# Masks as squares on ScalarE, both layer normalizations on GpSimd, hW copied out with its bias by VectorE

### What is the reference?

```python
h = relu(layernorm(x))
# relational sum; adj is 0 or 1 here, relations 2 to 40 are empty
vals = (h @ W_loop.T + b_loop) * sigmoid((h @ W_loop.T) @ Wg_loop.T + bg_loop)
x = x + relu(swap(adj == 1) @ vals)
h = relu(layernorm(x))
hW = h @ W_w.T + W_b
e = (hW @ Q_w.T + Q_b) @ swap(hW @ K_w.T + K_b) / sqrt(128)
e = leaky_relu(e, 0.2);  e = where(adj == 0, -1e9, e)
x = x + relu(softmax(e) @ hW)
```

### What does the change do?

Both masks are made by ScalarE as squares: adj squared is the one-hot of 1, and (adj - 1) squared is the mask of 0, where adj is 0 or 1. Their row sums, added, are the check, in place of a square of its own. GpSimd computes the negated mean and applies both normalizations, as (x + (-mean)) * rstd, four passes each. hW leaves PSUM by a VectorE add with its bias row, and the bias matmuls ahead of the hW products go; the products now wait until the hW before has been copied out. In the second pass (not run here) the masks are made exactly. GpSimd's order in a slot is first normalization, attention add, second normalization.

```diff
@@ GpSimd @@
-        def mask(pool, S, j, g):
-                pool.tensor_scalar(masked[r][:, :], adj[g % RING][:, :], 0.0, None, ALU.is_equal)
-        def one_hot(pool, S, j, g):
-                pool.tensor_scalar(onehot[r][:, :], adj[g % RING][:, :], 1.0, None, ALU.is_equal)
...
-        def inverse_deviation(pool, S, j, g, k):
+        def normalize(pool, S, j, g, k, tile, out):
...
-                pool.tensor_scalar(var_eps[k][:, :], mv[k][:, :, 1], EPS, None, ALU.add)\
+                pool.tensor_scalar(var_eps[k][:, :], mv[k][:, :, 1], EPS, 1.0, ALU.add, ALU.mult)\
                     .then_inc(S[f"var_eps{k}"], 1)
+                pool.tensor_scalar(neg_mean[k][:, :], mv[k][:, :, 0], -1.0, 0.0, ALU.mult, ALU.add)\
+                    .then_inc(S[f"neg_mean{k}"], 1)
                 pool.wait_ge(S[f"var_eps{k}"], lin(j, g, plus=1))
                 pool.tensor_tensor(rstd[k][:, :], var_eps[k][:, :], minus_half[:, :], ALU.pow)\
                     .then_inc(S[f"rstd{k}"], 1)
...
+                for b in range(PER):
+                    ins = pool.tensor_scalar(graph(out[g % 2], b), graph(tile[g % RING], b), neg_mean[k][:, b:b + 1],
+                                             rstd[k][:, b:b + 1], ALU.add, ALU.mult)
+                ins.then_inc(S[f"xn{k}"], 1)
 
         def pool_slot(pool, S, j, c):
-            mask(pool, S, j, c)
-            one_hot(pool, S, j, c + 1)
-            inverse_deviation(pool, S, j, c + 2, 0)
-            inverse_deviation(pool, S, j, c, 1)
+            normalize(pool, S, j, c + 2, 0, x, xn0)
             if not is_last(j, c - 3):
                 add_attention(pool, S, j, c - 3)
+            normalize(pool, S, j, c, 1, x1, xn1)
@@ ScalarE @@
-        def count_plain(act, S, j, g):
-                nc.scalar.activation(counted_out[:, :], adj[g % RING][:, :], ACT.Square, bias=minus_half[:, 0:1],
-                                     accum_out=at).then_inc(S["counted"], 1)
-        def hw_to_sbuf(act, S, j, g):
-                nc.scalar.activation(hW[r][:, :, :], hg_view[:, :, 0:D + 1], ACT.Copy).then_inc(S["hwS"], 1)
+        def one_hot(act, S, j, g, exact=False):
...
+                    nc.scalar.activation(onehot[g % 2][:, :], adj[g % RING][:, :], ACT.Square,
+                                         accum_out=sum_at(0, j, g)).then_inc(S["onehot"], 1)
+        def mask(act, S, j, g, exact=False):
...
+                    nc.scalar.activation(masked[g % 2][:, :], adj[g % RING][:, :], ACT.Square, bias=minus_one[:, 0:1],
+                                         accum_out=sum_at(1, j, g)).then_inc(S["masked"], 1)
@@ scalar_slot @@
             v_to_sbuf(act, S, j, c - 1)
-            count_plain(act, S, j, c - 1)
-            hw_to_sbuf(act, S, j, c - 1)
+            mask(act, S, j, c, exact)
             pT_to_sbuf(act, S, j, c - 2)
+            one_hot(act, S, j, c + 1, exact)
@@ VectorE @@
+        def hw_to_sbuf(dve, S, j, g):
...
+                dve.wait_ge(S["hw"], lin(j, g, plus=1))
+                wait(dve, S, "pv", lin(j, g, plus=-1))
+                nc.vector.tensor_tensor(hW[r][:, :, :], hg_view[:, :, 0:D + 1],
+                                        rows[:, 2 * D:3 * D + 1].unsqueeze(1).to_broadcast([128, PER, D + 1]), ALU.add)\
+                    .then_inc(S["hwS"], 1)
@@ vector_slot @@
-            if ends(j, c, 1):
-                second_norm(dve, S, j, c - 1)
-                scores_to_logits(dve, S, j, c - 2)
-            else:
-                scores_to_logits(dve, S, j, c - 2)
-                second_norm(dve, S, j, c - 1)
+            scores_to_logits(dve, S, j, c - 2)
             gated_values(dve, S, j, c)
             first_norm_stats(dve, S, j, c + 2)
             residual(dve, S, j, c, extra)
             invert_sums(dve, S, j, c - 2)
             second_norm_stats(dve, S, j, c)
-            first_norm(dve, S, j, c + 2)
+            hw_to_sbuf(dve, S, j, c - 1)
@@ hw_product, TensorE @@
+                wait(pe, S, "hwS", lin(j, g))
                 for b in range(PER):
-                    if b % 2 == 0:
-                        nc.tensor.matmul(hg_view[:, b:b + 2, 0:D + 1], spread[:, :], twice(parts[:, 2 * D:3 * D + 1]),
-                                         start=True, stop=False)
-                    ins = nc.tensor.matmul(hg_view[:, b, 0:D + 1], graph(h1T[r], b), w_hw[:, :], start=False,
-                                           stop=b % 2 == 1)
+                    ins = nc.tensor.matmul(hg_view[:, b, 0:D + 1], graph(h1T[r], b), w_hw[:, :], start=True, stop=True)
```

More of the change, by code:

```diff
@@ L23 @@
 SPREAD = 32
-PLAIN_SUM = 0.25 * W
-CONSTANTS = 7
+PLAIN_SUM = 1.0 * W
+CONSTANTS = 8
 NAMES = (
     "stats0 rstd0 xn0 h0_turned h0T hg tanh vals onehot agg x1 stats1 rstd1 xn1 h1_turned h1T v vT hw hwS "
-    "masked scores logits p p_turned pT pv rinv att y counted bn0 bn1 var_eps0 var_eps1 steep extra att_half y_half"
+    "masked scores logits p p_turned pT pv rinv att y bn0 bn1 neg_mean0 neg_mean1 off_one off_zero var_eps0 var_eps1 steep extra att_half y_half"
 ).split()
@@ L163, in build @@
         var_eps = [sb(f"var_eps{k}", [128, PER]) for k in two]
+        neg_mean = [sb(f"neg_mean{k}", [128, PER]) for k in two]
         rstd = [sb(f"rstd{k}", [128, PER]) for k in two]
+        squares = sb("squares", [128, 2, GROUPS])
         counted = sb("counted", [128, GROUPS])
-        counted_out = sb("counted_out", [128, W], BF16)
         ident = sb("ident", [128, 128])
@@ L173, in build @@
         minus_half = sb("minus_half", [128, PER])
+        minus_one = sb("minus_one", [128, 1])
         W_loop, Wg_loop, Q_w, K_w = (sb(n, [128, 128]) for n in ("W_loop", "Wg_loop", "Q_w", "K_w"))
@@ L186, in build @@
         rows = sb("rows", [128, 3 * D + 1])
[L187 to L190, removed]
+        rest = sb("rest", [128, 2 * D])
+        high = sb("high", [128, 2 * D], BF16)
+        middle = sb("middle", [128, 2 * D], BF16)
+        parts = sb("parts", [128, 2 * D], BF16)
         over = sb("over", [128, GROUPS])
@@ L218, in build @@
         half_hot = sb("half_hot", [128, 2 * D])
+        off_one = sb("off_one", [128, W])
+        off_zero = sb("off_zero", [128, W])
         zeros = sb("zeros", [128, D], BF16)
@@ L251, in load_adj @@
             wait(sp, S, "masked", lin(j, c, plus=-RING + 1))
-            wait(sp, S, "counted", lin(j, c, plus=-RING + 1))
+            wait(sp, S, "onehot", lin(j, c, plus=-RING + 1))
             sp.dma_start(adj[r][:, :].rearrange("p (b d) -> p b d", b=PER), adj_dram[lin(j, c)])\
@@ L322, in add_attention @@
                 pool.tensor_tensor(y[r][:, :], att[g % 2][:, :], x1[r][:, :], ALU.add).then_inc(S["y"], 1)
-        def inverse_deviation(pool, S, j, g, k):
+        def normalize(pool, S, j, g, k, tile, out):
             if has(j, g):
+                turned_name = f"h{k}_turned"
                 pool.wait_ge(S[f"stats{k}"], lin(j, g, plus=1))
                 apart(pool, j, passed)
-                pool.tensor_scalar(var_eps[k][:, :], mv[k][:, :, 1], EPS, None, ALU.add)\
+                pool.tensor_scalar(var_eps[k][:, :], mv[k][:, :, 1], EPS, 1.0, ALU.add, ALU.mult)\
                     .then_inc(S[f"var_eps{k}"], 1)
+                pool.tensor_scalar(neg_mean[k][:, :], mv[k][:, :, 0], -1.0, 0.0, ALU.mult, ALU.add)\
+                    .then_inc(S[f"neg_mean{k}"], 1)
                 pool.wait_ge(S[f"var_eps{k}"], lin(j, g, plus=1))
@@ L333, in inverse_deviation @@
                     .then_inc(S[f"rstd{k}"], 1)
+                wait(pool, S, turned_name, lin(j, g, plus=-1))
+                pool.wait_ge(S[f"neg_mean{k}"], lin(j, g, plus=1))
+                pool.wait_ge(S[f"rstd{k}"], lin(j, g, plus=1))
+                apart(pool, j, passed)
+                for b in range(PER):
+                    ins = pool.tensor_scalar(graph(out[g % 2], b), graph(tile[g % RING], b), neg_mean[k][:, b:b + 1],
+                                             rstd[k][:, b:b + 1], ALU.add, ALU.mult)
+                ins.then_inc(S[f"xn{k}"], 1)
         def pool_slot(pool, S, j, c):
-            mask(pool, S, j, c)
-            one_hot(pool, S, j, c + 1)
-            inverse_deviation(pool, S, j, c + 2, 0)
-            inverse_deviation(pool, S, j, c, 1)
+            normalize(pool, S, j, c + 2, 0, x, xn0)
             if not is_last(j, c - 3):
                 add_attention(pool, S, j, c - 3)
+            normalize(pool, S, j, c, 1, x1, xn1)
         def pool_program(pool, S):
@@ L388, in v_to_sbuf, with sum_at @@
                 nc.scalar.activation(vT[r][:, :], b_v[:, :], ACT.Identity, bias=v_bias[:, 0:1]).then_inc(S["vT"], 1)
-        def count_plain(act, S, j, g):
+        def sum_at(way, j, g):
+            col = lin(j, g)
+            return squares[:, way, col:col + 1] if isinstance(col, int) else squares[:, way, bass.ds(col, 1)]
+        def one_hot(act, S, j, g, exact=False):
             if has(j, g):
                 act.wait_ge(S["adj_in"][g % RING], dma_round(j, g))
```

(62 more changed lines are left out.)

### What does the profiler show before the change?

One profiled execution on the slowest core, in us unless ns is written; L12 is line 12 of the kernel. 1 busy time (PEld: TensorE's weight loads), 2 busy tenths in 40 slices (PEclk: granted clock), 3 DMA queues, 4 the chain that ended last, 5 costly groups with the idle time before them and its releaser, 6 DMA issues.

```text
span 172.4 us, 3973 instructions
## 1 busy us (share of the span) xinstructions
PE 150.0 (87%) x988; PEld 122.9 (71%) x988; DVE 137.7 (80%) x639; ACT 113.5 (66%) x339; POOL 109.3 (63%) x122
## 2 busy tenths in 40 slices
PE   6777969799999999999999999999999999969500
PEld 2346758587878788888888887889797988746400
DVE  0697899999999999999999999999999676664210
ACT  3124367487877778786868686869696968587700
POOL 3339687474778878787878787878787854530200
PEclk9999999999999999999999999999999999999985
DMA  3990204040303323232415141505050202040040
GB/s 96 255 258 0 63 4 122 0 123 1 116 11 92 93 85 103 75 110 59 123 41 144 50 133 32 151 24 159 23 159 0 61 0 61 0 124 1 0 122 13
DMA packets 26961, 13.29 MB, mean 77 GB/s; under 512 B 1344, under 2 KB 26944, under 8 KB 26944
## 3 DMA queue, kind: packets, MB, share of 16 engines
q1 hardware_dynamic: 26512, 12.92, 26.3%
q10 hardware_dynamic: 432, 0.20, 0.4%
HBM read 8.91 MB, written 4.19 MB: 76 GB/s over the span
## 4 chain that ended last, share of the span: by engine, by line
PE 39%; DVE 35%; issue 13%; POOL 3%; DMA 3%; ACT 2%; DVEq 0%; ACTq 0%; SPq 0%; POOLq 0%
DVE pool_of_tiles L476 14%; PE b_agg L638 9%; PE b_h L586 6%; DVE bn L466 6%; PE b_pT L586 4%; DVE steep L508 4%; PE b_e L673 4%; PE b_v L648 4%; PE b_hg L660 4%; DVE logits L513 3%; PE b_hg L606 3%; DMA pool_of_tiles<-in_x 3%; POOL rstd L332 3%; DVE mv L471 2%; DVE neg_max L513 2%
## 5 line engine op out<-in xcount | busy, mean ns | idle before, releaser
L476 DVE TENSOR_SCALAR pool_of_tiles<-pool_of_tiles,mv,rstd 128x128 f32<-128x128 f32 x128 | 42.7, 445 | 2.9 <-POOL rstd L332 2.8
L332 POOL TENSOR_TENSOR rstd<-var_eps,minus_half 128x4 f32<-128x4 f32 x32 | 33.3, 1041 | 2.7
L425 ACT ACTIVATE p<-logits,neg_max 128x128 f32<-128x128 f32 x64 | 25.4, 397 | 12.7 <-DVE neg_max L513 12.7
L329 POOL TENSOR_SCALAR var_eps<-mv 128x4 f32<-128x4 f32 x32 | 8.2, 256 | 39.6 <-DVE mv L471 39.6
L606 PE MATMUL b_hg<-w_hg,pool_of_tiles 128*128 128x256 f32 x128 | 32.8, 379 | 0.0
L466 DVE BATCH_NORM_STATS2 bn<-pool_of_tiles 128x6 f32<-128x128 f32 x128 | 27.8, 278 | 5.9 <-DMA pool_of_tiles<-in_x 5.8
L606 PEld LDWEIGHTS b_hg<-w_hg,pool_of_tiles 128*128 128x128 f32 x128 | 24.3, 190 | 4.4
L322 POOL TENSOR_TENSOR pool_of_tiles<-att,pool_of_tiles 128x512 f32<-128x512 f32 x15 | 19.0, 1269 | 10.0 <-ACT att L375 10.0
L313 POOL TENSOR_SCALAR onehot<-adj 128x512 f32<-128x512 int32 x16 | 23.8, 1490 | 1.3
L303 POOL TENSOR_SCALAR masked<-adj 128x512 bf16<-128x512 int32 x16 | 24.1, 1509 | 0.0
L508 DVE TENSOR_SCALAR steep<-b_e,hW 128x128 f32<-128x128 f32 x64 | 20.8, 346 | 3.9 <-PE b_e L673 3.4
(11 more groups left out here) (102 smaller groups left out, 257.9 us busy)
## 6 DMA issues: line engine op xcount, KB each, us to landing
pool_of_tiles<-in_x SPq DMA_DIRECT2D x16, 256.0 KB, 3.5
adj<-in_adj SPq DMA_DIRECT2D x16, 256.0 KB, 2.9
out<-pool_of_tiles SPq DMA_DIRECT2D x15, 256.0 KB, 3.0
out<-pool_of_tiles SPq DMA_DIRECT2D x2, 128.0 KB, 2.3
rows<-in_L_gnn_b_loop ACTq DMA_DIRECT2D x1, 64.0 KB, 3.3
rows<-in_L_gnn_bg_loop ACTq DMA_DIRECT2D x1, 64.0 KB, 3.8
W_loop<-in_L_gnn_W_loop SPq DMA_DIRECT2D x1, 64.0 KB, 3.8
rows<-in_L_gnn_W_b ACTq DMA_DIRECT2D x1, 64.0 KB, 4.6
```

Of the source, the lines that this page charges most:

```text
L332: pool.tensor_tensor(rstd[k][:, :], var_eps[k][:, :], minus_half[:, :], ALU.pow)\
L425: ins = nc.scalar.activation(graph(p[r], b), graph(logits[r], b), ACT.Exp, bias=neg_max[r][:, b:b + 1], scale=-1.0, accum_out=p_sum[r][:, ...
L476: ins = nc.vector.tensor_scalar(graph(tile_out, b), graph(tile, b), mv[k][:, b, 0:1], rstd[k][:, b:b + 1], ALU.subtract, ALU.mult)
```

### How long did it take before?

| | |
|---|---|
| time, median of 3 | 175.57 us (174.83 to 176.66) |
| span of the profiled execution | 172.4 us |
| TensorE matmul busy | 150.0 us (87%) |
| VectorE busy | 137.7 us (80%) |
| ScalarE busy | 113.5 us (66%) |
| GpSimd busy | 109.3 us (63%) |
| VectorE, both normalizations (L476) | 42.7 us, 128 passes, 445 ns each |
| ScalarE, check sum (L397) and hW copy (L407) | 11.4 us and 9.4 us, 16 passes each |
| TensorE, hW bias matmuls (L658) | 8.8 us, 32 |

### What did the forecast say?

A two-slot ring through GpSimd's normalizations was to bound the kernel: 15.3 us plus eight passes of about 0.27 us, 8.7 us a slot, saving 1.4 us over 14 slots, with the fill 2 to 3 us in all: 173.0 us, range 167.5 to 186 us.

### Faster or slower?

Run time went up by 6.3%.

The changed kernel took 186.62 us (median of 4, 185.57 to 187.82), against 175.74 us for the kernel before: ratio 1.063, 95% interval 1.056 to 1.071. The forecast was 173.0 us, in a range up to 186 us.

What follows compares the result with a forecast made beforehand.

Steps and rivals of the forecast that it cites:

- this loop: Ring over two slots: slot start to next slot's statistics, both GpSimd normalizations with the add between, then the slot after.
- 15.3 us for two slots: Two-slot ring without passes: 10.56 us to next statistics, perhaps 0.3 us less, plus GpSimd's 4.4 us and 0.6 us hand-overs.
- the operations of GpSimd beside the passes: GpSimd per slot: two powers of 1.04 us, attention add of 1.27 us, four small operations of 0.26 us; 4.4 us.
- the hand-overs: Waits within GpSimd's two normalizations and the add in the two-slot ring, put at 0.6 us.
- The time of a pass: One 128x128 GpSimd normalization pass, n, taken at about 0.27 us; the affine select of this shape took 0.29 us.
- the rival: GpSimd's two-scalar pass costs the mask pass's time per column: 0.56 us, slot 9.8 us, about 188 us; slower by over 1%: 0.37.
- the predicted gain of a slot: Steady slots: 8.7 us with the change against 8.80 us now, 1.4 us over 14 slots.
- the one slot of 8.80 us: Time between two TensorE starts on transposing the second normalization's output before the change, each having waited for VectorE's normalization.
- The fill: Stretch before the steady slots: should lose 1 to 2 us, since VectorE and ScalarE do less there.
- TensorE's and VectorE's savings: Per slot: TensorE loses two bias matmuls, about 0.2 us; VectorE loses normalizations, about 2.6 us, and gains hW, about 0.7 us.

### Why was the prediction wrong?

**The main cause.** The kernel became slower because both normalizations were put in series on GpSimd, inside a loop that closes once in two slots: statistics, then 8.4 us of GpSimd (first normalization, attention add, second normalization), then the start of TensorE's next slot, and from there through the softmax and the tanh to the statistics of the slot after it. A slot, the time from one start of TensorE's work on a group to the next, went from 8.69 to 9.45 us in the mean. With both normalizations back on VectorE and the rest of the change kept, the kernel took 173.0 us, against 175.9 us for the kernel before on the same chip; so their move costs 13.6 us of the 186.6 us. The rest of the change gains 1%, all of it in the fill: its first slot starts 2.0 us earlier, and its slots are 0.18 us longer than before. With the first normalization alone put back, the kernel took 175.8 us against 176.8 us for the kernel before.

**That this loop would bind: right.** The forecast gave 15.3 us for two slots plus eight times the time of one GpSimd pass. With the 0.453 us measured that is 18.9 us or 9.46 us a slot; the trace has 9.45 us. (Two of its smaller terms were off and nearly cancelled: the operations of GpSimd beside the passes took 4.1 us and not 4.4 us, the hand-overs about 1.1 us and not 0.6 us.) With constants for the scalars (0.298 us a pass) it gives 8.84 us, measured 8.75 us. One pass more in the second normalization lengthened a slot by 0.20 to 0.22 us, half of its duration of 0.45 us. With the attention add behind the second normalization, at the same GpSimd busy time, a slot fell to 8.81 us, so it is not GpSimd's load.

**The time of a pass: wrong, and this is the step that failed.** The forecast said 0.27 us, by a GpSimd select of 128x128 that took 0.292 us, shaded down. That operation has no operand from memory but its input. The same pass with two constants does take 0.298 us (0.27 us each when four follow each other), and the kernel with such passes, which leaves the normalizing out, took 174.8 us, no more than 2 us above the forecast; but with a mean and a deviation read for each partition it takes 0.453 us. Eight times 0.18 us in two slots are 0.7 us a slot, about 10 us of the 13.6 us by which the forecast was short. The slow bound was in the forecast as the rival, worked from the mask pass: 0.56 us and 188 us, nearer than the forecast itself. That it came within 2 us of the measured time is in part luck: by its own sum a slot would have taken 9.9 us (it says 9.8), longer than measured, and it counted on a shorter fill, where the fill got longer. The trace's evidence for that side, a GpSimd two-operand add of 1.27 us for 512 columns, or 2.5 ns a column, was not set against the select's row. Since the predicted gain of a slot was only 0.1 us, at 0.3 us a pass the change already broke even. And even that gain came from the one slot of 8.80 us that it was measured against: the mean slot before was 8.69 us, and 15.3 us + 8 x 0.27 us give 8.73 us, no gain. The likeliest case should not have been a gain.

**The fill: wrong in sign.** Said was 1 to 2 us less; it came out 3.2 us longer up to the first slot. That VectorE and ScalarE do less there agrees with one run: with the normalizations on VectorE the first slot starts at 20.8 us, 2.0 us earlier than before. But with them on GpSimd it starts at 26.0 us. Between these two kernels 5.2 us lie. By the starts of the same pieces, 0.4 us are there with the first statistics (the input landed later); 1.3 us are the first normalization itself, up to the first transposition (11.40 us against 9.72 us); 1.2 us more lie behind it, up to the first relational sum; 1.4 us are a wait in GpSimd's order; and 0.9 us are the second normalization itself. The rows of GpSimd in the fill of the changed kernel and, second, of the one with the normalizations on VectorE show the wait:

```profile
20.67 1.75 POOL L327 TENSOR_SCALAR pool_of_tiles<-pool_of_tiles,neg_mean,rstd 128x128 f32<-128x128 f32 x4 [0.21 <-POOL rstd L320]
22.50 0.20 POOL L315 TENSOR_SCALAR var_eps<-mv 128x4 f32<-128x4 f32 x1
...
24.12 1.75 POOL L327 TENSOR_SCALAR pool_of_tiles<-pool_of_tiles,neg_mean,rstd 128x128 f32<-128x128 f32 x4 [0.18 <-POOL rstd L320]
```

```profile
18.25 0.19 POOL L315 TENSOR_SCALAR var_eps<-mv 128x4 f32<-128x4 f32 x1 [0.78 <-DVE mv L468]
18.52 1.01 POOL L318 TENSOR_TENSOR rstd<-var_eps,minus_half 128x4 f32<-128x4 f32 x1
```

In the first, statistics of the first group's second normalization, ready at 21.0 us, wait until 22.5 us behind the passes of another group; in the second they are taken up within 0.1 us. The 1.2 us behind the first normalization go with slower matmuls. TensorE had waited 2.84 us for that normalization, and in the stretch from 9.5 to 16.5 us it was granted 0.76 of full speed (0.50, the lower level of 1.2 GHz, from 12 to 15 us), against 1.00 in the kernel before and in the one with the normalizations on VectorE; the first group's first half of gate matmuls took 2.0 us instead of 1.1 us. The granted clock does not tell all of it: with the attention add moved last, the same matmuls took 2.1 us in a stretch whose records show a granted clock of 1.00, and why stays open. That stretch in the changed kernel and, second, in the one before (span, busy us of the five engines, then the granted clock, DMA share and GB/s):

```profile
9.50:16.50 7.00, 4.96 (x20) 3.88 (x21) 2.16 (x12) 1.30 (x4) 4.93 (x11) 0.76 0.50 138
```

```profile
9.50:16.50 7.00, 4.67 (x27) 3.49 (x26) 6.01 (x23) 1.83 (x6) 4.31 (x5) 1.00 0.42 117
```

**TensorE's and VectorE's savings: without effect in the slots.** TensorE lost its bias matmuls and VectorE 29.6 us, and no slot got shorter by it, since neither set the pace any more. Where VectorE keeps the normalizations, faster passes give back 0.44 us of the 0.66 us a slot that hW takes, and a slot is 0.18 us longer than before.

### What carries over to other kernels?

An engine that is idle for a third of the span, and for a fifth of the steady slots, can still be the one that sets the pace: before work is moved to it, write down the loops through its program order, over as many slots as it takes to close them, and add up the latency, not the load. Price the moved operation from a row with the same kinds of operands; where there is none, forecast with the bound from the nearest slow row as the likely case if the fast one only breaks even. Take the present slot as a mean over many slots, and over an even number where they alternate. Two pieces in one engine's order that feed the same loop are worth splitting over two engines, or at least clearing of what stands between them.

### What did the runs show of the hardware?

- On GpSimd a tensor_scalar pass of 128x128 in f32, with two operations, takes 298 ns with constants and 453 ns with two scalars read for each partition. Against the 195 to 199 ns of the passes over 4 columns that is 0.8 ns a column and, if the small pass is a fair start cost for both, 2.1 ns a column. The Trainium skill, "GPSIMD Engine Reference", Engine selection, calls one-input elementwise work on GpSimd "roughly line-rate". The constant form agrees with that: its 298 ns are less than the 343 ns of VectorE's own normalization pass of this shape. The form with scalars from memory, 453 ns, does not.
- Between the power on GpSimd and the pass that waits for it lie 0.31 us in the steady slots, in which nothing runs there; 8.2 us over the kernel.
- VectorE's normalization passes were slowed by GpSimd's masks: four took 1.49 us beside a mask and 1.08 us without, in the kernel before (rows below); with the masks gone all 128 average 343 ns instead of 445 ns. The Trainium skill, "VectorE: DVE Perf Modes", in the section on two Vector instructions with no wait between them, says that an operation in a two-port mode reads through an interface shared with GpSimd; the traces agree with a shared path but do not show which.

```profile
91.02 1.51 POOL L303 TENSOR_SCALAR masked<-adj 128x512 bf16<-128x512 int32 x1
91.19 1.49 DVE L476 TENSOR_SCALAR pool_of_tiles<-pool_of_tiles,mv,rstd 128x128 f32<-128x128 f32 x4
...
96.80 1.08 DVE L476 TENSOR_SCALAR pool_of_tiles<-pool_of_tiles,mv,rstd 128x128 f32<-128x128 f32 x4
```
